# A graph layer's slot numbers: the cast to integers is done by ScalarE

**Profiler page.** One profiled execution on the slowest core, in us unless ns is written; L12 is line 12 of the kernel. 1 busy time (PEld: TensorE's weight loads), 2 busy tenths in 40 slices (PEclk: granted clock), 3 DMA queues, 4 the chain that ended last, 5 costly groups with the idle time before them and its releaser, 6 DMA issues.

```text
span 2695.5 us, 71346 instructions
## 1 busy us (share of the span) xinstructions
PE 2082.2 (77%) x15872; PEld 1702.0 (63%) x16068; DVE 2320.3 (86%) x8514; ACT 1447.7 (54%) x3604; POOL 1773.0 (66%) x1895
## 2 busy tenths in 40 slices
PE   4667666667666658888888888888888888889996
PEld 4545444445444437777777777777777777788875
DVE  6677777777777769999999999999999999978997
ACT  1456566666666655555555555655555555500355
POOL 4177777777777767777777777777777777710143
PEclk9788889888888889999999999999999999999998
DMA  4623333333333336666666666665666666678773
GB/s 149 221 85 93 98 93 99 92 98 92 99 92 99 92 100 191 186 189 192 189 186 187 188 187 186 200 191 185 188 188 186 189 189 191 190 224 255 236 232 129
DMA packets 237854, 435.18 MB, mean 161 GB/s; under 512 B 48843, under 2 KB 76435, under 8 KB 237667
## 3 DMA queue, kind: packets, MB, share of 16 engines
q1 hardware_dynamic: 179776, 309.51, 40.2%
q0 software_dynamic: 56256, 120.64, 12.5%
q10 hardware_dynamic: 1739, 4.09, 0.4%
HBM read 303.95 MB, written 130.09 MB: 161 GB/s over the span
## 4 chain that ended last, share of the span: by engine, by line
DVE 38%; issue 29%; POOL 14%; DVEq 6%; DMA 6%; PE 4%; ACT 1%; SPq 0%; POOLq 0%; ACTq 0%
POOL slots L509 14%; DVE rank_all L1074 9%; DVE arena L1051 6%; DVE next_slot L1077 6%; DVE arena L1095 5%; DMA slots<-arena,row_idx 5%; DVE agg_t L1126 4%; DVE arena L1063 2%; PE ps L721 2%; DVE row_idx L1086 1%; DVEq L1095 1%; DVE pick_bits L1042 1%; DVEq L1111 1%; DVEq L1126 1%; PE ps L596 1%
## 5 line engine op out<-in xcount | busy, mean ns | idle before, releaser
L509 POOL DMA_INDIRECT slots<-arena,row_idx x1664 | 1677.7, 1008 | 637.0 <-issue 499.4
L721 PE MATMUL ps<-arena 128*128 128x128 f32 x5728 | 788.1, 284 | 212.2 <-DVE agg_t L1126 209.4
L721 PEld LDWEIGHTS ps<-arena 128*128 128x128 f32 x5728 | 694.1, 192 | 282.9 <-DVE arena L1095 202.9
L852 ACT ACTIVATE arena<-ps,cut_sb 128x128 f32<-128x128 f32 x1664 | 475.6, 368 | 415.0 <-PE ps L693 412.1
L1074 DVE SCALAR_TENSOR_TENSOR rank_all<-ramp_sb,hi_f,next_slot 128x104 f32<-128x104 f32 x1664 | 531.4, 319 | 64.8 <-DVE row_idx L1086 26.7
L705 PE MATMUL ps<-w_f_sb,arena 128*128 128x128 f32 x3328 | 472.7, 289 | 120.1 <-DVE arena L1051 111.0
L1095 DVE SCALAR_TENSOR_TENSOR arena<-arena,block_low,ramp_sb 128x512 f32<-128x512 f32 x716 | 527.1, 744 | 19.7 <-DMA arena<-slots 19.1
L1077 DVE SCALAR_TENSOR_TENSOR next_slot<-ramp_sb,hi_f,next_slot 128x104 f32<-128x104 f32 x1664 | 535.0, 322 | 0.2
L705 PEld LDWEIGHTS ps<-w_f_sb,arena 128*128 128x128 f32 x3328 | 470.6, 204 | 48.3 <-issue 24.7
L670 PE MATMUL ps<-rbf_in,w_f_sb 128*128 128x512 f32 x832 | 469.1, 647 | 7.0 <-DMA rbf_in<-rbf_t 7.0
L703 PEld LDWEIGHTS ps<-bias,ones 128*128 128x128 bf16 x416 | 40.3, 97 | 560.6 <-DVE arena L1051 493.8
(11 more groups left out here) (111 smaller groups left out, 1050.1 us busy)
## 6 DMA issues: line engine op xcount, KB each, us to landing
arena<-slots SPq DMA_DIRECT2D x716, 264.0 KB
dst_rep_bits<-dst SPq DMA_DIRECT2D x208, 256.0 KB
slots<-arena,row_idx POOLq DMA_INDIRECT x1664
h_win<-h_parts SPq DMA_DIRECT2D x208, 96.0 KB
rbf_in<-rbf_t SPq DMA_DIRECT2D x208, 84.0 KB
h_parts<-agg_t SPq DMA_DIRECT2D x25, 384.0 KB, 3.3
x_in<-x_cols SPq DMA_DIRECT2D x25, 256.0 KB, 4.1
x_in<-x_rows SPq DMA_DIRECT2D x25, 256.0 KB, 2.7
```

The costliest lines, as they stand in the source:

```text
L509: nc.gpsimd.indirect_dma_start(out=slots, out_offset=bass.IndirectOffsetOnAxis(ap=row_idx[:, c % RING, q:q + 1].bitcast(u32), axis=0), in_ ...
L721: last = nc.tensor.matmul(chunk_bank(i, c, r)[:, 0:P], chunk[:, turn(c, r, CHUNK_BUFS), t, 0:FEAT], one_hot[:, turn(c, r, ONE_HOTS), t, :] ...
L852: last = nc.scalar.activation(h_cut[:, c % 2, q, :], ps_h[:, c % 2, q * FEAT:(q + 1) * FEAT], ACT.Copy, scale=cut_sb[:, ds(group(i, c) * T ...
```

**Old kernel.**

- median of 3 runs: 2693.07 us (2692.89 to 2696.69)
- the profiled execution, and its span: 2697.39 us, 2695.5 us
- VectorE (DVE) busy: 2320.3 us, 86% of the span
- TensorE (PE) busy: 2082.2 us, 77%
- GpSimd (POOL) busy: 1773.0 us, 66%; its indirect DMAs (L509) 1677.7 us, 1008 ns each
- ScalarE (ACT) busy: 1447.7 us, 54%; its small copy (L863) 188 ns each
- the cast (L1086), VectorE, 416 times: 70.7 us, 170 ns each; VectorE idle ahead of it 123.2 us, nearly all until an indirect DMA had landed

**Reference program.**

```python
h = x @ W_in
Wij = ssp(f_ij[:, 0, :] @ W_f1 + b_f1) @ W_f2 + b_f2     # ssp(x) = softplus(x) - log 2
x_ij = h[idx_j] * Wij * f_ij_cutoff                       # 212500 edges, 128 features
agg = jax.ops.segment_sum(x_ij, idx_i, num_segments=n_atoms)   # 12500 atoms
out = ssp(agg @ W_o1 + b_o1) @ W_o2 + b_o2
return _layernorm(x + out)
```

**Change tried.** The cast moves from VectorE's step to ScalarE's. On VectorE it was the last operation on group c + 1 in step c; on ScalarE it is done for group c in step c, between the absolute value and the exponential of group c + 1. Its waits are the same two.

```diff
@@ ScalarE
+            def slot_step(i, c):
+                if not exists(i, c):
+                    return
+                act.wait_ge(rank_done, (group(i, c) + 1) * TILES_PER_GROUP)
+                if exists(i, c - RING):
+                    act.wait_ge(landed[c % RING], ring_uses(i, c - RING))
+                nc.scalar.copy(row_idx[:, c % RING, :], slot_f[:, c % RING, :]).then_inc(slot_done, 1)
@@
             def edge_step(i, c):
                 abs_step(i, c + 1)
+                slot_step(i, c)
                 exp_step(i, c + 1)
                 ln_step(i, c + 1)
                 put_src(i, c + 1)
@@ VectorE
-            def slot_step(i, c):
-                if not exists(i, c):
-                    return
-                dve.wait_ge(rank_done, (group(i, c) + 1) * TILES_PER_GROUP)
-                if exists(i, c - RING):
-                    dve.wait_ge(landed[c % RING], ring_uses(i, c - RING))
-                nc.vector.tensor_copy(row_idx[:, c % RING, :], slot_f[:, c % RING, :]).then_inc(slot_done, 1)
@@
                 rank_step(i, c + 1, 3)
-                slot_step(i, c + 1)
                 table_step(i, c)
```

**Outcome.** Change in run time: -0.41%.

| | before | after |
|---|---|---|
| median | 2694.38 us (2692.89 to 2699.49, 6 runs) | 2684.41 us (2682.07 to 2685.6, 6 runs) |
| ratio, 95% interval | | 0.9959 (0.9946 to 0.9972) |
| span of the profiled execution | 2695.5 us | 2680.3 us |

The change makes the kernel 0.41% faster, 10 to 11 us; the prediction had 27 us. The profiled pair stands 15 us apart, a little more than the medians do.

A forecast was written before the change was run, and what follows sets the result against it. GpSimd's scatters were taken to set the pace before about 1080 us, VectorE from then on with GpSimd close behind. Sum: 2693 - 4 - 23 = 2666 us, range 2648 to 2686 us.

The forecast's parts named there:

- Taking it out of 248 groups frees 39 us: From 1080 us on, VectorE sets the lap; removing its 0.158 us cast from 248 groups frees 39 us.
- Nothing held it but the engine's own order: From 1080 us on, the cast on VectorE, median 0.158 us, was held by nothing except the engine's order.
- GpSimd's lap of 5.42 us as a cap: From 1080 us on, GpSimd's 1.016 us busy and 0.339 us issue per scatter make 5.42 us per group, close behind VectorE.
- this possibility (5.29 us): If issue gaps above 0.306 us hide waits for VectorE, GpSimd's own lap is 5.29 us; most of 39 us comes through.
- its 23 us: Gain taken from 1080 us on, out of the 39 us freed on VectorE.
- two cases: From 1080 us on: most of the 39 us if GpSimd's longer issue gaps hide waits for VectorE, otherwise about 18 us.
- Before 1080 us little was won: Before 1080 us GpSimd's scatters set the pace; of 31.6 us message waits some 8 us can be won, 4 counted.
- ScalarE's copy did no harm: ScalarE, busy share 0.59, gets one copy per group, like ones taking 0.188 us; the scatter should rarely wait for it.
- The strongest rival: Before 1080 us the copy delays scatters 0.19 us in 168 groups, costing 32 us: 2702 us; no separate chance given.

The follow-up runs named there:

- the spare casts: Changed kernel with a same-size cast of constants put back on VectorE: without a wait 2681.74 us, behind a wait for the fourth rank 2694.32 us.

**Why the prediction was right in direction and wrong in size.**

The change makes the kernel 10 to 11 us faster (2694.38 to 2684.41 us, ratio 0.9959, 0.9946 to 0.9972). The main cause is the wait that went with the cast. The cast was the last operation of VectorE's loop body and waited for the fourth rank, which had only just been made; the instruction stream stood at that wait, the loop's branch came only after it, and once in six groups the engine ran empty (0.51 us idle before, 0.22 us after). A lap is the time from one group's softplus on VectorE to the next one's; the 38 laps with such a loop's end took 237.9 us before and 224.6 us after, 13.3 us less; the other 202 laps from group 176 on took 1081.0 and 1081.8 us. With a cast of the same size put back on VectorE without a wait the kernel took 2681.74 us; with the wait for the fourth rank in front of it, 2694.32 us. The kernel before took 2696.77 us beside them.

- **"Taking it out of 248 groups frees 39 us" is the step that failed.** The prediction took the cast's duration of 0.158 us as its price. In a plain lap the cast cost nothing: the rank behind it waits for the update of `next_slot` ahead of it, and starts 0.45 us after that update's start with the cast between them and 0.46 us without. Both laps are 5.34 us. With update and rank moved apart in the changed kernel, by an operation that depends on neither, the lap fell to 5.14 us and the time to 2633.41 us.
- **"Nothing held it but the engine's own order" left out the wait.** The cast itself was not late, but its wait held the stream: the loop's branch began 0.33 us after the start of the last update before, and 1.12 us ahead of it after. The prediction had no term for this, and it is where the gain came from.
- **The busy time did not show this.** VectorE was busy 338 of 350 us, but instructions overlap (an update of 0.32 us is followed after 0.24 us where the next operation needn't wait), and all of an update counts as busy while the next dependent operation waits for it. 97% busy was read as no slack; there was 0.2 us per group of it, the 5.34 us less the 5.14 us.
- **GpSimd's lap of 5.42 us as a cap missed.** The prediction let GpSimd, with 0.339 us of issue per scatter, pass on only part of the 39 us. With VectorE's plain lap at 5.14 us these gaps fell to 0.305 us and GpSimd ran a lap of 5.23 us, so it was not the cap in either kernel. The prediction named this possibility (5.29 us); its 23 us lay between two cases that both took the 39 us as given.
- **Before 1080 us little was won, as forecast, but how little was not resolved.** 4 us were forecast. From the first group's softplus on VectorE to that of group 167 the kernel before took 868.0 us and the changed one 863.2 us. But the changed kernel with its first one-hot moved has nothing to move in this stage and took 867.6 us, and the kernel before with the same reordering also 867.6 us. With the spare casts it was 864.7 and 865.1 us. So the gain here is somewhere from nothing to 5 us. The landing wait of 120.9 us on VectorE had kept GpSimd waiting very little: GpSimd's waits for messages were 31.6 us before and 16.6 us after.
- **ScalarE's copy did no harm, as forecast.** It took 0.186 us a group from 1100 us on. The strongest rival, 32 us lost because the copy delays the message before 1080 us, did not happen: VectorE's idle time behind the logarithm rose from 42.3 to 85.3 us, but GpSimd waited 0.3 us in all for ScalarE's copy of `src`, and the stage got no longer.
- **That the time fell inside the range, and in the forecast direction, was luck,** because what came in for the 39 us was a saving that the prediction did not list. From the softplus of group 175 to the last group's the profiled pair differs by 12.6 us: 13.3 us won at the loop's ends, 0.8 us lost in the other laps.

The Trainium skill, "Advanced Engine Details and Errata", section "Sequencer and Instruction Queues", has an engine's sequencer push engine instructions into a queue, where they wait for their semaphores, and read the next. The trace agrees where the cast's wait is gone: the branch at 1591.7 us ran 1.1 us ahead of the update that precedes it in the program. With the wait it did not: the branch at 1600.9 us came 0.3 us after that update's start, so this wait held the reading too.

The Trainium skill, "VectorE: DVE Perf Modes", advises in the section "Rules for kernel authors" to keep the number of chained operations down rather than their semaphores, and has in the section "The DRAIN you can't avoid" a chain in which a semaphore after each operation costs nothing extra. At the end of this loop the measurement decides otherwise: one wait for a result just made cost 12.6 us, and one more operation without a wait cost nothing.

**What to carry to other kernels.**

Before an operation is priced by its duration, read the starts of its neighbours: what matters is when the next operation could start without it. Here a cast between a write and the read that waits for it cost nothing. Look for such adjacent pairs themselves; moving one independent operation between them took the changed kernel from 2684.41 to 2633.41 us, five times what this change was worth. And in a loop, a wait in the last operation of the body can also delay the branch, 12.6 us here over the whole kernel, so try to keep the last operations free of waits for results just made.

**What was not expected of the hardware.**

- A VectorE operation that waits by semaphore for the one ahead of it starts 0.45 us after that one's start, an independent one after 0.24 us, with the same 0.32 us of work (128x104 f32).
- A cast of 0.16 us delays the independent operation behind it by 0.07 us.
- The loop's branch stretched the time from update to rank from 0.45 us to 0.90 us where the body ended with an instruction that waits for a result just made, and only to 0.54 us where it ended with one that doesn't.
